# Attention prologue: two keys and queries projections first, the first row-maximum pass spread over three projections with three banks

**Profiler page.** The page is one execution under the profiler, slowest core; times in us unless marked ns, Lnnn a source line. Parts: engine busy times, 40 slices in busy tenths (PEclk is TensorE's granted clock), DMA queues, the critical chain, the costliest instruction groups (busy, mean ns, idle before and its releaser), DMA issues. The chain is left out here.

```text
span 3035.1 us, 50649 instructions
## 1 busy us (share of the span) xinstructions
PE 2620.5 (86%) x15056; PEld 1810.9 (60%) x15056; DVE 1819.1 (60%) x4485; ACT 1081.8 (36%) x2317; POOL 1123.2 (37%) x801
## 2 busy tenths in 40 slices
PE   7799997889998799653768999988799996996999
PEld 6556653655654588542645555545556553885887
DVE  5577775547776433688764666764577774225453
ACT  2155454135555211352511445552155454002000
POOL 7265653445664100000043555636265552001111
PEclk9999998999999899766979999989899998998999
DMA  4223221323231421000233323222323223433111
GB/s 149 87 81 104 64 75 63 117 71 104 77 86 42 161 69 55 0 0 7 83 132 95 106 61 93 73 83 74 90 81 103 64 75 112 146 131 146 63 69 42
DMA packets 121079, 252.95 MB, mean 83 GB/s; under 512 B 12720, under 2 KB 39728, under 8 KB 120880
## 3 DMA queue, kind: packets, MB, share of 16 engines
q1 hardware_dynamic: 120912, 251.03, 25.9%
HBM read 166.57 MB, written 84.41 MB: 83 GB/s over the span
## 5 line engine op out<-in xcount | busy, mean ns | idle before, releaser
L605 ACT ACTIVATE a_prob<-a_pst 128x512 f32<-128x512 f32 (+3 forms) x1536 | 660.7, 493 | 581.8 <-PE a_pst L886 576.2
L698 DVE CUSTOM_DVE_ANT_0 a_psh<-a_psh,a_edge 128x128 f32<-128x128 f32 (+3 forms) x1024 | 479.5, 518 | 247.7 <-PE a_psh L839 218.8
L839 PE MATMUL a_psh<-a_kst,a_qst 127*128 127x512 f32 (+3 forms) x1536 | 494.6, 371 | 79.4 <-DMA a_qst<-q 52.7
L886 PE MATMUL a_pst<-a_qst,a_kst 128*128 128x512 f32 (+2 forms) x1536 | 490.1, 374 | 22.7 <-DMA a_qst<-rowmax 17.8
L509 POOL TENSOR_TENSOR a_prob<-a_prob 128x2048 f32<-128x2048 f32 (+1 forms) x96 | 405.6, 4226 | 241.6 <-PE a_ppv L902 241.6
L839 PEld LDWEIGHTS a_psh<-a_kst,a_qst 127*128 127x128 f32 x1536 | 272.1, 191 | 321.9 <-DVE a_mx L701 104.7
L701 DVE TENSOR_REDUCE a_mx<-a_psh 128x1 f32<-128x512 f32 x512 | 328.2, 685 | 117.3 <-PE a_psh L839 116.4
L886 PEld LDWEIGHTS a_pst<-a_qst,a_kst 128*128 128x128 f32 x1536 | 289.4, 195 | 164.2 <-ACT a_prob L605 105.0
L902 PE MATMUL a_ppv<-a_prob,a_vg 128*32 128x512 f32 (+3 forms) x3072 | 319.8, 503 | 0.0
L915 PE MATMUL a_pden<-a_prob,a_ones 128*32 128x512 f32 (+3 forms) x2304 | 220.4, 475 | 13.8 <-POOL a_prob L509 13.8
L494 POOL TENSOR_SCALAR_AFFINE_SELECT a_prob<-a_prob 128x512 f32<-128x512 f32 x256 | 162.4, 640 | 184.7 <-ACT a_prob L605 184.3
(11 more groups left out here) (228 smaller groups left out, 4222.5 us busy)
## 6 DMA issues: line engine op xcount, KB each, us to landing
a_qst<-q SPq DMA_DIRECT2D x192, 256.0 KB, 4.4
a_wraw<-in_wqkv SPq DMA_DIRECT2D x52, 512.0 KB, 4.3
q<-a_stg_hi SPq DMA_DIRECT2D x64, 256.0 KB, 2.1
q<-a_stg_lo SPq DMA_DIRECT2D x64, 256.0 KB, 2.4
a_kst<-kT SPq DMA_DIRECT2D x96, 128.0 KB, 2.6
oT<-a_oT SPq DMA_DIRECT2D x32, 256.0 KB, 2.4
oT<-a_vT SPq DMA_DIRECT2D x32, 256.0 KB, 2.9
h_oraw<-oT SPq DMA_DIRECT2D x16, 512.0 KB, 4.0
```

What stands on the lines that cost most here:

```text
L605: act.activation(prob[k % len(prob)][:, h, off:], pst[:, (k * GH + h) % 3, off:], ACT.Exp, scale=scale).then_inc(s["exp_done"], 1)
L698: part = dve.tensor_tensor_reduce(scores, scores, edge[:, BANK - n:], 1.0, 2 * MASKED, ALU.add, ALU.max, mx_hq[kc][:, h, qt:qt + 1])
L839: mm = pe.matmul(psh[:, at, i * n:(i + 1) * n], qst[par][0:P - 1, h, qt * P:(qt + 1) * P], kst[par][0:P - 1, kc * BANK:kc * BANK + n], sta ...
L886: pe.matmul(pst[:, (k * GH + h) % 3, off:], kst[par][:, ki * P:(ki + 1) * P], qst[par][:, h, qc * BANK + off:(qc + 1) * BANK], start=True, ...
```

**Starting point.**

| | us |
|---|---|
| median of 3 runs (lowest, highest) | 3039.46 (3035.17, 3039.74) |
| profiled execution, its own time | 3036.84 |
| its span in the profile | 3035.1 |
| TensorE matmul busy | 2620.5 (86%) |
| VectorE busy | 1819.1 (60%) |
| GpSimd busy | 1123.2 (37%) |
| ScalarE busy | 1081.8 (36%) |
| row-maximum with mask, L698, one of 1024, mean | 0.518 |
| reading its accumulator, one of 1024, mean | 0.141 |
| row-maximum without mask, L701, one of 512, mean | 0.685 |
| copy of values on VectorE, L783 and L791, one | 0.69 |
| rotation on VectorE, L686 and L687, the two parts of one | 0.69 and 0.73 |
| GpSimd low part of a weight chunk, L455, mean | 2.381 |
| load of a weight chunk, issue to landing, median | 4.3 |
| load of stacked queries, issue to landing, median | 4.4 |

**Computes.**

```python
x = x + L0_attn(layernorm(x)); x = x + L0_ffn(layernorm(x))
x = x + L1_attn(layernorm(x)); x = x + L1_ffn(layernorm(x))

def attn(x, wq, wk, wv, wo):          # 32 query heads, 8 key/value heads of 32, causal
    q, k, v = x @ wq, x @ wk, x @ wv  # q is 1024 wide, k and v are 256 wide
    q, k = rope(q), rope(k)
    scores = mask(q @ k.T / sqrt(32))
    return softmax(scores) @ v @ wo
```

**Modification.** The chunks of the weights are laid out so that the prologue projects keys 0, queries 0, keys 1, values 0, queries 1, values 1. The steps S are placed between the pieces of the projections 3 to 5 (44 pieces instead of 19), and the steps S, VT and MT have the PSUM banks 0 to 2 and the projections 3 to 5 (before: 0 and 1, and 2 to 5). The stores, loads and splits are put in the order that this needs, the transposed maxima have a tile of their own, and the row maximum is sent as the last transfer of the prologue.

```diff
@@ prologue
-        if step[0] == "P" and (4, 0) <= step[1:3] <= (5, 0):
+        if step[0] == "P" and step[1] >= VALUES[0]:
             n += 1
             while k * S_STEPS < n * len(USES) and k < len(USES):
                 out.append(("S", k))
...
-S_STEPS = 3 * PIECES - 5
-VALUES = (3, 4)
-LO_ORDER = (0, 1, 2, 5)
+S_STEPS = 6 * PIECES - 4
+VALUES = (3, 5)
+LO_ORDER = (0, 1, 2, 4)
@@ attention
-    plan_pro, U_PRO, _ = bank_plan(pro, (0, 1), spare=(2, 3, 4, 5))
+    plan_pro, U_PRO, _ = bank_plan(pro, (0, 1, 2), spare=(3, 4, 5))
...
-        mT = vT[0:GH * ST_, 0:P]
+        mT = sb("mT", [GH * ST_, P])[:, :]
@@ sync, batch
-                for p in range(2, 8):
-                    load_w(b * N_WCHUNK + p, p, p % 2)
-                    if p in (2, 3):
-                        store_k(b, p - 2)
-                    if p in (4, 7):
-                        g = p // 7
-
-                        sp.wait_ge(s["k_out"], b * 64 + 64)
+                def keys_and_queries(g):
+
+                    if g == 0:
+                        sp.wait_ge(s["k_out"], b * 64 + 32)
                         sp.sem_inc(s["sp_turn"], 1)
                         sp.wait_ge(s["st_ready"], ST0 + b * NG * NU * GH)
                         sp.sem_inc(s["sp_turn"], 1)
-                        if g == 1:
-                            row_max(b, 0, 0)
-                        stack_keys(b, g, g)
-                        for c in range(2 - g):
-                            sp.wait_ge(s["q_lo"], b * RB + 4 + 2 * g + c + 1)
-                            stack_queries(b * 2 * NG + g * 2 + c, g, c)
+                    stack_keys(b, g, g)
+                    for c in range(2 - g):
+                        sp.wait_ge(s["q_lo"], b * RB + 2 * LO_ORDER.index((1, 4)[g]) + c + 1)
+                        stack_queries(b * 2 * NG + g * 2 + c, g, c)
+
+                load_w(b * N_WCHUNK + 2, 2, 0)
+                store_k(b, 0)
+                load_w(b * N_WCHUNK + 3, 3, 1)
+                keys_and_queries(0)
+                load_w(b * N_WCHUNK + 4, 4, 0)
+                store_k(b, 1)
+                load_w(b * N_WCHUNK + 5, 5, 1)
+                load_w(b * N_WCHUNK + 6, 6, 0)
+                keys_and_queries(1)
+                load_w(b * N_WCHUNK + 7, 7, 1)
+                sp.wait_ge(s["k_out"], b * 64 + 64)
+                sp.sem_inc(s["sp_turn"], 1)
+                row_max(b, 0, 0)
@@ gpsimd, batch
-                        if c == 1 and p not in VALUES:
-                            for h in range(2 if p < 5 else 1):
+                        if p in (1, 4) and c == 0:
+                            part_lo(b * RB + 2 * LO_ORDER.index(p), 0)
+                        if c == 1 and p in (0, 1, 2):
+                            for h in range(p % 2, 2):
                                 part_lo(b * RB + 2 * LO_ORDER.index(p) + h, h)
-                    if what == "VT" and p == VALUES[1] and piece == [1]:
-                        pool.wait_ge(s["v_ready"], b * 4 + 4)
-                        copy_v(b, 0, 0)
-                        copy_v(b, 1, 1)
+                    if what == "VT" and piece == [1]:
+                        pool.wait_ge(s["v_ready"], b * 4 + 2 + 2 * VALUES.index(p))
+                        pool.sem_inc(s["pool_turn"], 1)
+                        if p == VALUES[0]:
+                            copy_v(b, 0, 0)
+                            copy_v(b, 1, 1)
@@ scalar, batch
-                    if p == 2:
+                    if p == 4:
                         act.wait_ge(s["k_out"], b * 64 + 64)
-                    if p == 5:
-                        act.wait_ge(stacked[0][0], (b * 4 + 1) * QS)
                     if p not in VALUES:
-                        for c in range(2 if p < 5 else 1):
+                        for c in range(2 if p < 4 else 1):
+                            if p == 2:
+                                act.wait_ge(s["q_out"], (b * 2 * NG + c + 1) * 32)
                             part_hi(b * N_WCHUNK + p, c)
@@ qkv_layout
-    w = np.concatenate([wk, wq[:, :P], wv, wq[:, P:]], axis=1).reshape(KC, P, N_WCHUNK, P).transpose(2, 1, 0, 3)
+    w = np.concatenate([wk[:, :P], wq[:, :P], wk[:, P:], wv[:, :P], wq[:, P:2 * P], wv[:, P:], wq[:, 2 * P:]], axis=1).reshape(KC, P, N_WCHUNK, P).transpose(2, 1, 0, 3)
```

**Outcome.** Change in run time: -2.9%.

The changed kernel takes 2951.35 us (median of 4 runs, 2949.29 to 2954.46) against 3039.6 us before (4 runs, 3035.17 to 3042.58): a ratio of 0.9709, with a 95% interval from 0.9692 to 0.9726. That is 88 us, where 30 were forecast and 40 were the far end of the range. The profiled spans differ by as much: 3035.1 and 2947.6 us.

The account below looks back on a forecast made before the run. It took TensorE as the path in the prologue, held up in gaps by VectorE: 7.3 and 0.61 us gained, about 1 lost, net 7, four times, 28 to 30 us. Forecast 3010 us, 8 times in 10 between 2999 and 3027.

Parts of the forecast that it names:

- net 7 us: Each prologue: 7.3 us of gaps and a 0.61 us wait gained, about 1 us lost at its end; four times.
- 0.61 us at the start of the pass: Start of the prologue's row-maximum pass: TensorE's wait for queries, counted as gained.
- TensorE would set the pace: Row-maximum pass over 44 pieces: TensorE needs about 43 us, VectorE some 34, so TensorE bounds it.
- 7.3 were counted: Row-maximum pass before: of 32.20 us TensorE has at most 24.9 of work, so at least 7.3 us are short gaps.
- about 1 us by the values' transposes: End of the prologue: TensorE waits for the transposes' copies out, where it waited 1.87 us for a rotation; about 1 us lost.
- about in time: Row maximum's way through memory after the pass: some 7 us of cover, about what it needs in later groups.
- The 2.4 us: Later groups: the wait left over for the row maximum, taken as 28.5/12 = 2.4 us.
- The way to slower: Strongest case against: late queries, exposed maximum, tail and lower clock cost 12.9 us against 8.9 won, 3055 us; slower: 0.04.
- late first queries: Prologue, case for slower: queries took 19.8 us from their first half to the scores and now have 17.0.
- an exposed maximum: After the prologue's pass, case for slower: the row maximum is exposed by 3 us.
- a clock of 0.9: Prologue, case for slower: denser matmuls draw a clock of 0.9 over 45 us, costing 4.5 us.
- The 8.9 us: Case for slower: the gain set against 12.9 us of costs, giving 3055 us.

**Why the prediction was wrong: right about the prologue, blind to the group behind it.**

The kernel became 88 us faster (3039.6 to 2951.35 us); 30 were forecast, with 2999 to 3027 us as the range. The direction was right and the size was not.

**The main cause was not in the sum at all.** The forecast added up the prologue (the projections and the first row-maximum pass, ahead of the eight groups of a batch) as net 7 us, four times, and ended its account at the first matmul of the first group. What that group would gain it put at nothing, without a reason. But the first group computes the row maximum for the second group of heads, and needs that group's queries at its very start. Before, these were the last projection of the prologue, the low part of their first half waited on GpSimd behind the rotation of the other half, and then came a store and a load: TensorE stood still for 11.02 us in the first of the four first groups, and for 9.73, 10.10 and 9.80 us in the others. The change projects them one chunk earlier and splits their first half at once; in the first batch their load is issued at 98.65 us instead of 128.32, and the waits are gone. The four first groups went from 54.5 to 56.7 us each to about 41.8, together 53 us of the 88. Two runs show that this is the cause: with only the second queries put last again, split and stacked late, and all else of the change kept, the kernel took 3000.58 us instead of 2951.35 and its first groups 54.1 to 55.0 us; with the old kernel and only the split of that half moved ahead, the waits fell to between 5.2 and 6.8 us and the kernel went from 3036.66 to 3022.78 us.

The page of the kernel before had the hint: 52.7 us of TensorE's idle time in front of the row-maximum scores ended with loads of stacked queries, in 18 waits of up to 11.0 us. The forecast counted one of those waits, 0.61 us at the start of the pass, and did not ask where the rest was.

**Each of those waits cost more than itself.** The first group lost 14.9 us, and 11.0 and 0.7 were waits for queries. In the rest TensorE was not idle but slower: for the same 292 matmuls it was busy for 44.37 us before and 41.15 after. That is the clock. The stretches of the kernel before, ahead of the wait, in it and behind it (after the length, TensorE's busy us; the granted clock third from the end):

```profile
120.00:124.20 4.20, 2.33 (x10) 1.61 (x9) 1.34 (x3) 0.38 (x1) 2.47 (x2) 1.00 0.00 0
124.20:135.20 11.00, 0.05 (x1) 0.00 (x0) 0.00 (x0) 1.19 (x3) 1.33 (x2) 0.67 0.59 165
135.20:138.60 3.40, 3.33 (x10) 2.85 (x11) 1.10 (x8) 0.37 (x1) 0.00 (x0) 0.50 0.01 5
138.60:142.00 3.40, 3.40 (x12) 2.92 (x11) 0.00 (x0) 1.35 (x4) 0.64 (x1) 0.55 0.01 2
142.00:146.00 4.00, 4.00 (x26) 2.96 (x29) 2.49 (x11) 2.54 (x8) 1.90 (x2) 1.00 0.01 4
```

The granted clock was 1.00 before the wait (2.4 GHz), 0.67 on average while TensorE waited, and 0.50 behind it (1.2 GHz), and matmuls ran at the lower level for most of the 6.8 us after the wait. The starts of neighbouring projection matmuls there and after, in the timeline of TensorE:

```profile
137.99 0.63 PE L818 MATMUL a_psh<-a_xT_hi,a_w_hi 128*128 128x512 f32 x1
138.42 0.63 PE L818 MATMUL a_psh<-a_xT_lo,a_w_hi 128*128 128x512 f32 x1
...
142.01 0.39 PE L818 MATMUL a_psh<-a_xT_hi,a_w_hi 128*128 128x512 f32 x1
142.24 0.40 PE L818 MATMUL a_psh<-a_xT_lo,a_w_hi 128*128 128x512 f32 x1
```

They are 0.43 us apart, then 0.23. The two stretches with clocks of 0.50 and 0.55 lose 1.70 and 1.53 us (3.40 times 0.50 and 0.45), 3.2 together. That is what was left, 14.9 less 11.7, and what TensorE was busy for longer, 44.37 less 41.15. After the change the group's clock is 1.00. The Trainium skill, page "TensorE: Matmul & The Clock Gate", section "HAM oscillation — how this bites in real kernels", reckons the extra time as the throttled time times (1 − 1.2/2.4); that rule gives half of the time at the low level, here an estimated 6.5 of the 6.8 us, and the measured 3.2 us agree with it.

**The prologue was forecast closely.** The argument was that VectorE held the row-maximum pass (busy for 28.31 of 32.20 us), that TensorE had at most 24.9 us of work there, and that with its scores spread over 44 pieces of projection (three matmuls each) instead of 19 TensorE would set the pace: net 7 us a prologue, 28 to 30 in all. Measured were 7.4, 9.1, 9.5 and 8.5 us, 34.5 in all. TensorE was estimated at about 43 us in the pass and VectorE at 34; the trace has 41.40 us, with VectorE busy for 32.84. The gaps were there as forecast: the old pass of 32.1 us and the 25 further pieces at 0.68 us make 49.1, and the new one took 41.4, that is 7.7 us less, where 7.3 were counted (by the same count 8.1, 8.7 and 7.8 in the other three). Where the rest of the further 1 to 2 us of the later prologues comes from was not separated. In one respect the nearness is luck. The forecast took the new order as free but for its tail. With the old pass of 19 pieces and two banks under the new order the kernel took 3006.53 us, 55 more than the changed one, and its prologues were 25 us longer than in the kernel before: the new order makes a weight load late, and TensorE waits for what hangs on it (3.77 us in the first prologue, 0.71 with the spread pass). That the spread pass hides this too was in no term of the sum. With the spread pass and only two banks the kernel took 2959.2 us, so the third bank is a side matter.

**The costs were judged rightly.** The end of the prologue, behind the pass, was to lose about 1 us by the values' transposes. They waited 0.94 us and took 1.09, as before, and TensorE then waited 1.64 for their copies out, where it had waited 1.87 for a rotation: 0.7 us more. The row maximum was to be about in time: the first scores start at 115.99 us without any wait for it. The 2.4 us that the forecast took for this wait in later groups was a mean of unlike ones: before the change TensorE's waits for it were four of 3.9 to 4.1 us and four of 0.2 to 0.6, in 28 later groups.

**The way to slower did not happen.** It had late first queries, an exposed maximum and a clock of 0.9. The 8.9 us that it sets against these costs is not what the forecast had listed as won (7.3 and 0.61, so 7.9); with 7.9 it comes to about 3060 us instead of 3055. The first queries were there in time (the pass starts at 66.40 us, with 0.43 us of idle time that no transfer ended); the change splits their first half as soon as it is rotated, which the forecast did not count, and no run separates how much that did. The maximum was not exposed, and the granted clock was 1.00 in the stretch from 36 us to the end of the first prologue. The clock did matter, but in another place: it fell in the pauses of the first groups before the change, and not in the denser pass, where it was 1.00 both before and after.

**What to carry to other kernels.**

When a change moves the order in which results are made, follow each result to its first reader, also past the end of the stage that makes it, and ask what ended the wait in front of that reader before. A row of the page that names one releaser with a large total (52.7 us) has to be laid out wait by wait before a sum is made, since the few long ones may lie outside the stretch under study. And a pause of TensorE is to be priced with the slow matmuls behind it: here 11.0 us of waiting brought 3.2 us more.

**What the runs showed of the hardware that was not expected.**

Behind a single wait of 11.02 us for a transfer the granted clock was 0.50, and it stayed low after the work had begun again, for most of 6.8 us, with matmuls of 512 columns 0.43 us apart instead of 0.23. When the second queries were split earlier in the kernel before and the wait was 6.71 us, the clock still was 0.50 in the 3.4 us after it and 0.91 in the 3.5 us after those:

```profile
125.40:132.10 6.70, 0.02 (x1) 0.00 (x0) 0.00 (x0) 1.18 (x3) 0.06 (x1) 0.79 0.80 188
132.10:135.50 3.40, 3.37 (x10) 2.89 (x11) 1.10 (x8) 0.40 (x1) 0.00 (x0) 0.50 0.04 16
135.50:139.00 3.50, 3.50 (x18) 3.01 (x18) 0.87 (x4) 2.52 (x7) 0.64 (x1) 0.91 0.01 2
```

The first group took 50.7 us there instead of 56.7. Of these 6.0 us, 4.3 are the shorter wait, 0.6 a second wait for queries that shrank from 0.70 to 0.15 us, and 1.1 the shorter busy time of TensorE (44.37 to 43.27 us).
